# Rotary self-attention in one core's perceiver kernel: scores in 64-row halves, head mask folded into the output weights

**Trace summary.** How to read it: one execution, slowest core, us unless ns; L and a number is a source line. 1 busy time by engine, 2 the same in 40 slices (tenths; PEclk the granted TensorE clock), 3 DMA queues, 4 the chain that set the end, 5 groups by cost and what they waited for, 6 DMA issues and landing times. The chain is left out here.

```text
span 1628.3 us, 36589 instructions
## 1 busy us (share of the span) xinstructions
PE 1421.2 (87%) x10404; PEld 1066.8 (66%) x10404; DVE 1176.2 (72%) x2957; ACT 876.4 (54%) x2756; POOL 728.5 (45%) x949
## 2 busy tenths in 40 slices
PE   2899999688799869999999566569999999999998
PEld 1566666477699847777777222256777777777775
DVE  6699999693000148888887677758988988888888
ACT  1466666322233236666665132268776777677765
POOL 0488778202100413333332575216655656566664
PEclk7899999797899989999999755569999999999999
DMA  2222221122444312222221000042000000000000
GB/s 82 69 72 71 71 71 58 36 85 97 130 150 154 104 38 60 58 58 58 58 55 46 0 1 0 20 142 73 3 4 2 2 2 4 2 2 2 4 2 4
DMA packets 102380, 79.41 MB, mean 49 GB/s; under 512 B 9860, under 2 KB 98648, under 8 KB 102168
## 3 DMA queue, kind: packets, MB, share of 16 engines
q1 hardware_dynamic: 81142, 57.36, 12.6%
q10 hardware_dynamic: 19618, 18.00, 3.3%
q0 software_dynamic: 1536, 3.15, 0.7%
HBM read 48.72 MB, written 12.78 MB: 38 GB/s over the span
## 5 line engine op out<-in xcount | busy, mean ns | idle before, releaser
L1911 ACT ACTIVATE f_scaled<-psum,f_gate 128x128 f32<-128x128 f32 x1024 | 279.6, 389 | 63.5 <-DVE f_gate L2030 32.6
L2064 DVE SCALAR_TENSOR_TENSOR f_acc<-psum,f_gate,f_acc 128x128 f32<-128x128 f32 x960 | 259.5, 343 | 33.6 <-PE psum L1811 32.7
L1957 POOL TENSOR_TENSOR consts<-f_scaled 128x512 f32<-128x512 f32 x128 | 166.0, 1297 | 200.6 <-ACT f_scaled L1911 198.6
L1443 ACT ACTIVATE d_prob<-d_prob,d_ntop 128x257 f32<-128x257 f32 x256 | 128.1, 501 | 106.2 <-DVE d_ntop L1381 104.0
L1309 PE MATMUL psum<-ctx_all,d_qbd 128*128 (+1 forms) x512 | 127.6, 393 | 7.2 <-DMA d_mask_rows<-mask_dram 5.8
L1376 DVE TENSOR_TENSOR d_prob<-psum,d_mask_rows 128x514 f32<-128x514 f32 x128 | 88.2, 689 | 48.7 <-PE psum L1309 48.3
L1809 PE MATMUL psum<-f_w_hi,f_xs_lo 128*128 128x512 f32 x256 | 115.7, 452 | 5.3 <-ACT f_scaled L1911 4.8
L1809 PE MATMUL psum<-f_w_hi,f_cT_lo 128*128 128x512 f32 x256 | 114.6, 448 | 1.2 <-DVE f_acc L2064 0.8
L1292 POOL TENSOR_TENSOR d_invrep<-d_inv,consts 128x128 f32<-128x128 f32 x64 | 25.5, 399 | 199.6 <-DVE d_inv L1416 152.8
L1309 PEld LDWEIGHTS psum<-ctx_all,d_qbd 128*128 128x128 f32 x512 | 93.6, 192 | 28.5 <-issue 9.3
L738 PE MATMUL psum<-convw,p_ctxT 128*128 128x128 f32 x768 | 103.3, 287 | 4.6 <-PEq L1007 3.7
(11 more groups left out here) (302 smaller groups left out, 3411.9 us busy)
## 6 DMA issues: line engine op xcount, KB each, us to landing
ctx_all<-a_ctxT ACTq DMA_DIRECT2D x64, 129.5 KB, 2.2
p_ctxT<-ctx_all SPq DMA_DIRECT2D x64, 129.5 KB, 2.0
d_mask_rows<-mask_dram SPq DMA_DIRECT2D x64, 128.5 KB
a_ctx_in<-in_ctx SPq DMA_DIRECT2D x64, 128.0 KB, 2.2
v_dram<-p_v ACTq DMA_DIRECT2D x64, 128.0 KB, 2.3
c_w<-in_L_ffn_W SPq DMA_DIRECT2D x32, 256.0 KB
d_v<-v_dram SPq DMA_DIRECT2D x64, 128.0 KB
wall<-in_L_ffn_v_w SPq DMA_DIRECT2D x4, 512.0 KB, 4.0
```

Of the source, the lines that this page charges most:

```text
L1443: ins = nc.scalar.activation(prob[:, j % 2, g, :], prob[:, j % 2, g, :], ACT.Exp, bias=ntop[:, j % 2, g:g + 1], accum_out=total[:, j % 2, ...
L1911: a = nc.scalar.activation(scaled[:, (k - VL) % 2, e, :], psum[:, V_BANK + f, FP * (e % 4):FP * (e % 4 + 1)], ACT.Copy, scale=gate[:, (k - ...
L1957: nc.gpsimd.tensor_tensor(half, scaled[:, c, 0:4, :], scaled[:, c, 4:8, :], ALU.add).then_inc(v_half, 1)
L2064: ins = nc.vector.scalar_tensor_tensor(acc[:, e % 4], part, g, acc[:, e % 4], ALU.mult, ALU.add)
```

**Starting point.**

| what | value |
|---|---|
| time, median of 3 runs | 1631.4 us (1626.19 to 1632.31) |
| the profiled execution's own time / its span | 1630.0 us / 1628.3 us |
| first and last start of the subtraction L1642 (16 tiles) | 934.2 and 1039.6 us |
| two starts of the row maximum L1640 in the middle, from the timeline | 987.32 and 995.07 us |
| probabilities times V (L1613, 32 instructions) at 987.18 us | 0.75 us |
| granted TensorE clock from 930 to 1047 us / over the whole span | 0.54 / 0.911 |
| VectorE, TensorE, GpSimd, ScalarE busy from 930 to 1047 us | 89.65, 70.33, 65.50, 35.10 us |

**Reference program.**

```python
def _L1_attn_ref(x, wq, bq, wk, bk, wv, bv, wo, bo):
    Q = (x @ wq.T + bq).reshape(B, S, H, dk).transpose(0, 2, 1, 3)
    K = (x @ wk.T + bk).reshape(B, S, H, dk).transpose(0, 2, 1, 3)
    V = (x @ wv.T + bv).reshape(B, S, H, dk).transpose(0, 2, 1, 3)
    Q, K = _rope(Q, K)
    score = jnp.einsum('bhqd,bhkd->bhqk', Q, K) / jnp.sqrt(jnp.asarray(dk, x.dtype))
    attn_w = jax.nn.softmax(score, axis=-1)
    out = jnp.einsum('bhqk,bhkd->bhqd', attn_w, V)
    out = out.transpose(0, 2, 1, 3).reshape(B, S, D)
    return out @ wo.T + bo
# ...
x = x + _L1_attn_ref(_layernorm(x, axis=-1), ...)
```

**Patch.**

- The scores of a batch are two matmuls of 64 rows (8 heads) each in place of one of 128 rows; the masked keys hold 8 heads in place of 16, so GpSimd writes 256 columns for each batch in place of 512, and a matmul streams 256 columns in place of 512. The two halves go to two banks, both used by every tile, so the scores of a tile wait for the subtraction of the tile before it.
- The mask of the heads goes into four copies of the output weights (wo_of), made once by GpSimd at the start of the stage. ScalarE copies the product out in one instruction in place of four, VectorE's two additions are gone, and the output projection is four matmuls that accumulate, and the bias, in place of one and the bias. The copied product has two buffers in place of one.

```diff
-        kbd = sb("kbd", [PT, 2, TPB, NH, L])
+        kbd = sb("kbd", [PT, 2, TPB, RH, L])
...
+                nc.gpsimd.tensor_tensor(wo_of[:], wo.unsqueeze(1).broadcast_to([PT, HG, D]),
+                                        cst["head4"].unsqueeze(2).broadcast_to([PT, HG, D]), ALU.mult
+                                        ).then_inc(wo_made, 1)
...
-                                        [PT, NH, L]),
-                                    cst["head16"].unsqueeze(2).broadcast_to([PT, NH, L]), ALU.mult)
+                                        [PT, RH, L]),
+                                    cst["head8"].unsqueeze(2).broadcast_to([PT, RH, L]), ALU.mult)
...
-                            wait_count(pe, sub_done, m - 1)
+                            wait_count(pe, sub_done, m)
+                            pe.sem_inc(s_open)
                             for b in range(TPB):
-                                mm = nc.tensor.matmul(psum[32 * b:32 * (b + 1), c, :], qs[:, c, L * b:L * (b + 1)],
-                                                      kbd[:, c, b], start=True, stop=True, tile_position=(0, 32 * b))
+                                for r in range(2):
+                                    rows = slice(ROWS * r, ROWS * (r + 1))
+                                    mm = nc.tensor.matmul(psum[32 * b:32 * (b + 1), S_BANK + r, 0:RH * L],
+                                                          qs[rows, c, L * b:L * (b + 1)], kbd[rows, c, b],
+                                                          start=True, stop=True, tile_position=(ROWS * r, 32 * b))
...
-                            pe.wait_ge(heads_done, m + 1)
+                            pe.wait_ge(wo_made, 1)
+                            pe.wait_ge(attn_kept, m + 1)
                             wait_count(pe, x_done, m)
                             o = psum[:, O_BANK, 0:D]
-                            nc.tensor.matmul(o, heads[:], wo, start=True, stop=False)
+                            for h in range(HG):
+                                nc.tensor.matmul(o, attn[:, c, h].rearrange("p b l -> p (b l)"), wo_of[:, h],
+                                                 start=(h == 0), stop=False)
...
-                        if is_live(i, j, OUT):
-                            m = n - OUT
-                            dve.wait_ge(attn_kept, m + 1)
-                            nc.vector.tensor_tensor(pairs[:], attn[:, 0:2].rearrange("p h b l -> p h (b l)"),
-                                                    attn[:, 2:4].rearrange("p h b l -> p h (b l)"), ALU.add
-                                                    ).then_inc(pairs_done, 1)
-                            dve.wait_ge(pairs_done, m + 1)
-                            wait_count(dve, o_done, m)
-                            nc.vector.tensor_tensor(heads[:], pairs[:, 0], pairs[:, 1], ALU.add
-                                                    ).then_inc(heads_done, 1)
...
-                            wait_count(act, pairs_done, m)
-                            for h in range(HG):
-                                ins = nc.scalar.activation(attn[:, h], psum[:, A_BANK:A_BANK + TPB, L * h:L * (h + 1)],
-                                                           ACT.Copy, scale=cst["head4"][:, h:h + 1])
-                            ins.then_inc(attn_kept, 1)
+                            wait_count(act, o_done, m - 1)
+                            nc.scalar.activation(
+                                attn[:, c].rearrange("p h b l -> p b h l"),
+                                psum[:, A_BANK:A_BANK + TPB, 0:PT].rearrange("p b (h l) -> p b h l", l=L),
+                                ACT.Copy).then_inc(attn_kept, 1)
```

More of the change, by code:

```diff
@@ L1546, in rope_self_attention @@
             ([None], [wk], st.col["L1_attn_bk"], 1.0, raw[:, 1])])
+        ROWS, RH = PT // 2, NH // 2
+        by_row = lambda a: a.rearrange("p (r h) -> p r h", r=2)
         xs = sb("xs", [PT, 2, PT])
         qs = sb("qs", [PT, 2, PT])
-        kbd = sb("kbd", [PT, 2, TPB, NH, L])
+        kbd = sb("kbd", [PT, 2, TPB, RH, L])
         v = sb("v", [PT, 2, D])
@@ L1557, in rope_self_attention @@
         inv = sb("inv", [PT, NH])
-        attn = sb("attn", [PT, HG, TPB, L])
-        pairs = sb("pairs", [PT, 2, TPB * L])
-        heads = sb("heads", [PT, TPB * L])
+        attn = sb("attn", [PT, 2, HG, TPB, L])
+        wo_of = sb("wo_of", [PT, HG, D])
         (xs_kept, qs_kept, kbd_done, v_done, v_kept, s_done, top_done, sub_done, exp_done, total_done, inv_done,
@@ L1564, in rope_self_attention @@
              "total_done", "inv_done", "norm_done", "pT_done", "pv_done", "attn_kept", "o_done", "x_done"))
-        pv_open, x_seen, pairs_done, heads_done = map(sem, ("pv_open", "x_seen", "pairs_done", "heads_done"))
-        V_BANK, A_BANK, O_BANK = 2, 3, 7
+        s_open, pv_open, x_seen, wo_made = map(sem, ("s_open", "pv_open", "x_seen", "wo_made"))
+        S_BANK, V_BANK, A_BANK, O_BANK = 0, 2, 3, 7
         SC, NORM, PV, OUT = 1, 2, 3, 4
+        scores = psum[:, S_BANK:S_BANK + 2, 0:RH * L].rearrange("p r (h k) -> p r h k", k=L)
         is_live = lambda i, j, lag: live(i, j, lag, NT, 2)
@@ L1620, in step @@
                             m = n - OUT
-                            pe.wait_ge(heads_done, m + 1)
+                            c = (j - OUT) % 2
+                            pe.wait_ge(wo_made, 1)
+                            pe.wait_ge(attn_kept, m + 1)
                             wait_count(pe, x_done, m)
                             o = psum[:, O_BANK, 0:D]
-                            nc.tensor.matmul(o, heads[:], wo, start=True, stop=False)
+                            for h in range(HG):
+                                nc.tensor.matmul(o, attn[:, c, h].rearrange("p b l -> p (b l)"), wo_of[:, h],
+                                                 start=(h == 0), stop=False)
                             nc.tensor.matmul(o, cst["ones"][0:1, :], out_bias[:], start=False, stop=True
@@ L1631, in _ @@
                 over_k = lambda a: a.unsqueeze(2).broadcast_to([PT, NH, L])
+                over_row_k = lambda a: by_row(a).unsqueeze(3).broadcast_to([PT, 2, RH, L])
                 def step(i):
@@ L1637, in step @@
                             m, c = n - SC, (j - SC) % 2
-                            sc = psum[:, c, :].rearrange("p (h k) -> p h k", k=L)
                             dve.wait_ge(s_done, m + 1)
-                            nc.vector.tensor_reduce(top[:], sc, AX_X, ALU.max).then_inc(top_done, 1)
+                            nc.vector.tensor_reduce(by_row(top[:]), scores, AX_X, ALU.max).then_inc(top_done, 1)
                             dve.wait_ge(top_done, m + 1)
-                            nc.vector.tensor_tensor(prob[:, c], sc, over_k(top[:]), ALU.subtract).then_inc(sub_done, 1)
-                        if is_live(i, j, OUT):
-                            m = n - OUT
-                            dve.wait_ge(attn_kept, m + 1)
-                            nc.vector.tensor_tensor(pairs[:], attn[:, 0:2].rearrange("p h b l -> p h (b l)"),
-                                                    attn[:, 2:4].rearrange("p h b l -> p h (b l)"), ALU.add
-                                                    ).then_inc(pairs_done, 1)
-                            dve.wait_ge(pairs_done, m + 1)
-                            wait_count(dve, o_done, m)
-                            nc.vector.tensor_tensor(heads[:], pairs[:, 0], pairs[:, 1], ALU.add
-                                                    ).then_inc(heads_done, 1)
+                            nc.vector.tensor_tensor(prob[:, c].rearrange("p (r h) k -> p r h k", r=2), scores,
+                                                    over_row_k(top[:]), ALU.subtract).then_inc(sub_done, 1)
                         if is_live(i, j, NORM):
@@ L1695, in step @@
                             m = n - PV
+                            c = (j - PV) % 2
                             act.wait_ge(pv_done, m + 1)
-                            wait_count(act, pairs_done, m)
-                            for h in range(HG):
-                                ins = nc.scalar.activation(attn[:, h], psum[:, A_BANK:A_BANK + TPB, L * h:L * (h + 1)],
-                                                           ACT.Copy, scale=cst["head4"][:, h:h + 1])
-                            ins.then_inc(attn_kept, 1)
+                            wait_count(act, o_done, m - 1)
[3 more added lines that the diff above has]
+                                ACT.Copy).then_inc(attn_kept, 1)
                 steps(act, step)
```

**After the run.** Faster: a run takes 2.2% less time than it did.

| | before | changed |
|---|---|---|
| time, median of 4 runs each | 1631.17 us (1626.19 to 1632.31) | 1593.76 us (1591.82 to 1594.90) |
| ratio, 95% interval | | 0.9775 (0.9753 to 0.9798) |
| profiled execution's own time / span | 1630.0 / 1628.3 us | 1594.9 / 1593.0 us |
| first and last start of the subtraction | 934.16 and 1039.56 us | 934.64 and 1003.25 us |
| granted clock, 950 to 990 us | 0.54 | 0.87 |

The changed kernel is 37.4 us faster by the medians and 35.3 us by the spans of the two profiled executions. In these the fifteen intervals from the first subtraction to the last shrank from 105.4 to 68.6 us, which is 36.8 us: the whole gain lies in this pipeline. Ahead of it the first subtraction came 0.5 us later (934.16 and 934.64), and what follows it (the end of the stage and the feed-forward) took 1.0 us more, 589.8 in place of 588.7 us.

What follows compares the result with a forecast made beforehand. The prediction took a VectorE-TensorE ring, 7.75 us a tile, as the bound, then each engine's own work. Between 18 us saved (low clock) and 33 (high), a mean of 5.3 us a tile saves some 26: 1605 us, range 1592 to 1616.

Steps and rivals of the forecast that it cites:

- The ring opens and VectorE keeps 4.5 us of work, about 4.8 with small waits: Middle tiles: without 1.15 us of waiting and some 2.1 of additions, VectorE's 7.75 us a tile falls to 4.5.
- TensorE needs 6.1 us a tile at 1.2 GHz: Middle tiles: six products 4.4 us, scores about 1.0, product with V 0.75; TensorE limits while its clock is low.
- the 3.5 forecast: TensorE's need in us a tile at the high clock; VectorE then limits, 16 tiles in about 85 us, 33 saved.
- The clock swings, with a mean of 5.3 us a tile: Middle tiles: TensorE idle a quarter of the time, so its clock alternates; some 26 us saved.
- the 18 that the forecast named for a clock that stays low: Saving in us if TensorE stays at 1.2 GHz and limits: 16 tiles in about 100 us.
- The additions are lengthened beside GpSimd: VectorE's two additions a tile, put at 1.15 and 0.93 us long beside GpSimd's masking.
- The rival, halves that run one after the other: 64-row score halves not side by side, five products at 1.2 GHz: about 8 us a tile, 1636 us; chance of slower 0.03.
- GpSimd's copy of the weights adds about 1 us once, and the single pair of score banks costs nothing: Copy made once, about 1 us; the score banks wait only for a subtraction that is long done.

**Why the direction was right and the size too small.**

The forecast was 1605 us with a range from 1592 to 1616; measured were 1593.76 us, 1.8 us above the lower end. 37.4 us were gained where 26 were forecast.

**What made the kernel faster.** Before, VectorE's two additions stood in a ring with TensorE: the additions released the output projection, behind it in program order came V and the scores, and these released VectorE's next row maximum. A tile took 7.72 us in the middle. Folding the mask into the output weights takes the additions off VectorE and the projection out of the ring; done alone it gained 28.1 us. The halved scores and keys, alone, gained 20.4 us. Both together gained 37.4, as then VectorE's own work sets the tile, 4.66 us. Two tests bear this out: one more VectorE reduction lengthened a tile by 0.61 us, and twice the scores on TensorE by nothing (4.63 us). The second also raised TensorE's clock from 0.87 to 0.98, so for the low level the evidence is the changed kernel's timeline: in one of nine tiles of the middle VectorE waited for the scores, 0.47 us. The clock itself, 0.54 before and 0.87 after, is a small part of the gain: in a tile wholly at 1.2 GHz TensorE's pieces took 5.20 us in all, still 2.5 less than the 7.72 us of a tile before.

**The ring opens and VectorE keeps 4.5 us of work, about 4.8 with small waits:** right. Measured were 4.66 us.

**TensorE needs 6.1 us a tile at 1.2 GHz:** this is the step that failed. It charged each of five products of the output projection, and that of V, at 0.73 us, the distance between two products that do not follow one another in a chain. The four products that accumulate took 2.01 us in all, 0.50 each. The rest of that sum held: 0.72 for the bias, 0.73 for V, 1.03 for the scores, 0.71 for the product with V. It comes to 5.20 us, 0.9 less than forecast and only 0.5 over what VectorE needs. At the high level the same pieces took 1.09, 0.42, 0.41, 0.62 and 0.46 us, 3.0 in place of the 3.5 forecast.

**The clock swings, with a mean of 5.3 us a tile:** the swing was there (0.58 to 0.94 in stretches of 10 us, 0.87 over 950 to 990 us), its price was not. A tile wholly at the low level costs half a microsecond in place of 1.3, and most stretches were above the low level, so the mean over all fifteen intervals was 4.57 us. Against the 105.4 us before, 5.3 us for each of the fifteen saves 25.9 us, the 26 of the forecast, and 4.57 saves 36.8: this term holds 10.9 of the 11.4 us by which the forecast fell short. Not all of it is the clock: 5.7 us lie in the nine intervals of the middle, and 3.6 in the first four, which took 4.41 us each while the pipeline fills and which the forecast priced like the middle. By the same fifteen intervals, 6.1 us a tile would have saved 14 us and not the 18 that the forecast named for a clock that stays low; its 26 does not use that number.

**The additions are lengthened beside GpSimd:** right. With GpSimd's masking almost gone and all else as before, they fell from medians of 1138 and 929 ns to 415 and 292 ns, worth 15.8 us. With masking instructions of about half the length (0.65 in place of 1.10 us) the medians were 852 and 498 ns. The Trainium skill states it on its page "SBUF — State Buffer", section "SBUF: two separate sides": of a VectorE instruction with two SBUF inputs and a GpSimd instruction that reads SBUF, whichever starts first keeps the other out for its whole length. The traces agree: the subtraction, with one input in PSUM, kept 0.69 us in every kernel, while additions and normalization, with two SBUF inputs, grew beside GpSimd (the normalization took a mean of 692 ns with the halved scores and keys alone and 1119 ns with the folded mask alone).

**The rival, halves that run one after the other:** it did not come. Twice as many matmuls of half the columns took 1.03 us in place of 1.87 at the same low clock, so the two row halves ran side by side. The Trainium skill, "TensorEngine Tiling (Array Packing)", section "Available Configurations", lists 64x32 as eight tiles. The trace agrees: the eight products of a tile stand in it as 64*32 forms, and the group took 1.03 us.

**GpSimd's copy of the weights adds about 1 us once, and the single pair of score banks costs nothing:** right in both. The copy took 1.04 us, and the first subtraction came 5.4 us after GpSimd's start in the stage (929.24 to 934.64) where it came after 4.4 us with the halved scores and keys alone (929.61 to 934.02), which have no copy. Before, with keys that took twice as long to make, it came after 6.8 us (927.32 to 934.16). No wait of TensorE for the subtraction shows in the middle.

**What to carry to other kernels.**

Where two engines wait for each other in turn, find the ring and ask what each engine needs on its own; the larger of these sums is the new time, and TensorE's is to be worked out at both clock levels. Price accumulating matmuls from a chain of them, not from a single one with a switch before and after. An elementwise VectorE instruction on two SBUF tensors beside a busy GpSimd has a length that belongs to GpSimd, so a mask moved into weights that are made once takes away instructions that cost more there than they would alone.

**What the runs showed of the hardware.**

- At the 1.2 GHz level, eight instructions of one chain of float32 products (128 columns) took 2.01 us and two took 0.73 us (the changed kernel, 988.86 to 990.87 and 991.59 to 992.32 us). Two equations with one price for each instruction and one for each change from one group of products to the next give 0.21 and 0.30 us; that is an estimate from these two distances.
- Here more work for TensorE raised its clock and more work for VectorE lowered it. Between 950 and 990 us the granted clock was 0.87 in the changed kernel, 0.98 with the scores made twice and 0.63 with one more VectorE reduction. The four executions of each say the same over the whole span: 0.924 to 0.931, 0.932 to 0.935 and 0.919 to 0.922. The window of the last:

```profile
950.00:990.00 40.00, 35.45 (x477) 23.05 (x461) 35.14 (x70) 12.41 (x37) 18.66 (x32) 0.63 0.00 1
```

  In this last one TensorE shows more busy time (35.45 us) than in the kernel with twice the scores (31.51), as the same instructions take longer at the low level: here a larger busy share does not go with a higher clock.
